# Remaking the loads, the norms' engine, the last batch's path and the value step's place in a fused attention and expert block

## The edit

- More matmuls of zeros at the start (12 for 8), during the first norm (5 for 2) and in places of pairs 1 to 3 (3 for 2), and 2 new ones in the last batch's path.
- The fetch of batch 0's stacked rows is cut in two (pairs 2 and 3, then 4 to 7); ScalarE instead of VectorE copies the second half of pair 1's stacking.
- The experts' weights get their identity in eight additions over pairs 5 to 12 instead of one in pair 1; the scaled weights of batch 3 are made at pair 33.
- Except for the first and last norm, GpSimd also normalizes (four operations after its Newton steps); the output projection moves from (6, 1) to (6, 2).
- The value step stands between the two score groups of a place.
- GpSimd masks the odd experts of batches 0 and 1; VectorE masks all 8 of batch 2, into 8 buffers, and they are fed a few places later. After the last places, the last norm ends right where it began, batch 2's result goes through the value bank ahead of batch 3's gate, and batch 3's experts are filled one expert to a bank, picked with predicated copies and added to x in two halves.

```diff
-    FILL_START, FILL_NORM, FILL_AFTER, FILL_PLACE = 8, 2, {"norm1": 3, "key": 2}, 2
+    FILL_START, FILL_NORM, FILL_AFTER, FILL_PLACE = 12, 5, {"norm1": 3, "key": 2}, 3
+    FILL_BACK = 2
...
-            (5, 2): [("attn", 1)], (6, 1): [("outproj", 1)],
-            (7, 0): [("expert_back", 2)]}
+            (5, 2): [("attn", 1)], (6, 2): [("outproj", 1)], (7, 0): [("expert_back", 2)]}
+    SIDE_LAST = {(8 * B, 0): [("gate", B - 2)], (8 * B, 2): [("gate_onehot", B - 2)], (8 * B + 1, 2): [("ew_rows", 0)],
+                 (8 * B + 5, 2): [("attn", B - 1)], (8 * B + 6, 1): [("outproj", B - 1)],
+                 (8 * B + 8, 0): [("norm2", B - 1)], (8 * B + 8, 1): [("gate", B - 1)]}
...
-    FEED_LAST = {(4, 1): 0, (4, 2): 1, (5, 1): 2, (6, 0): 3, (6, 2): 4, (7, 0): 5, (7, 1): 6, (7, 2): 7}
-    BY_POOL = {(b, e) for b in range(B - 1) for e in ([4, 7] if b < B - 2 else [4, 5, 6, 7])}
+    FEED_LAST = {(5, 0): 0, (5, 1): 1, (5, 2): 2, (6, 1): 3, (6, 2): 4, (7, 0): 5, (7, 1): 6, (7, 2): 7}
+    MASK_LAST = {(8 * B + 4, 0): range(0, 4), (8 * B + 4, 2): range(4, 8)}
+    BY_POOL = {(b, e) for b in range(B - 2) for e in range(1, E, 2)}
...
-    LAST = 8 * (B + 1) + 7 + 1
+    LAST = 8 * B + 9
...
@@ fetch_parts (SyncE)
-                first = EARLY if b == 0 else 0
-                for par in range(2):
...
+                for first, n, sem in ((EARLY, EARLY, stacked_early), (2 * EARLY, PAIRS - 2 * EARLY, stacked[0])) \
+                        if b == 0 else ((0, PAIRS, stacked[b % 2]),):
+                    for par in range(2):
...
@@ newton_steps (GpSimd)
-                last.then_inc(rstd_ready, 1)
+                name, b = NORMS[n]
+                src = x_sb[:, b, :, :] if name == "norm1" else x1[:, b % 2, :, :]
+                pool.wait_ge(side_filled, USE[NORMS[n - 1]] + 1)
+                for t in range(TT):
+                    last = nc.gpsimd.tensor_scalar(normed[:, t, :], src[:, t, :], meanvar[:, t, 0:1],
+                                                   rstd[:, t:t + 1], ALU.subtract, ALU.mult)
+                last.then_inc(norm_done, 1)
...
-                    if (g, k) == (1, 0):
+                    if k == 1 and 5 <= g < 5 + E:
...
-                        nc.gpsimd.tensor_tensor(ew_sb[:, :, :], ew_in[:, :, :],
-                                                ident_sb[:, :].unsqueeze(1).broadcast_to([128, E, 128]), ALU.add)\
+                        nc.gpsimd.tensor_tensor(ew_sb[:, g - 5, :], ew_in[:, g - 5, :], ident_sb[:, :], ALU.add)\
...
@@ TensorE, each place
                 scores(g, k, 0)
-                scores(g, k, 1)
                 if value_step(g, k):
                     values(*value_step(g, k))
+                scores(g, k, 1)
...
+                if (g, k) == BACK_LAST:
+                    pe.wait_ge(e_emptied, B - 1)
+                    pe.wait_ge(v_emptied, NP // 2)
+                    turned(v_bank, lambda t: backT[:, 128 * t:128 * t + 128], ident_sb[:, :]).then_inc(back_filled, 1)
+                    keep_clock(FILL_BACK, a_bank[0])
...
-            for i in range(2 * TT):
...
-                half, t = divmod(i, TT)
-                nc.tensor.matmul(ALL_BANKS[i][:, :], h2T[:, (B - 1) % 2, 128 * t:128 * t + 128],
-                                 ew_gated[:, 4 * half:4 * half + 4, :].rearrange("p e d -> p (e d)"),
-                                 start=True, stop=True).then_inc(all_filled, 1)
+            for e in range(E):
...
+                for t in range(TT):
+                    last = nc.tensor.matmul(ALL_BANKS[e][:, 128 * t:128 * t + 128],
+                                            h2T[:, (B - 1) % 2, 128 * t:128 * t + 128], ew_gated[:, e, :],
+                                            start=True, stop=True)
+                last.then_inc(all_filled, 1)
...
@@ ScalarE, batch 0's stacking (and VectorE's copy of pair 1 is gone)
+                        for at in (0, R_HALF) if k else (0,):
+                            nc.scalar.activation(stack[at:at + R_HEAD, k * T:k * T + T],
+                                                 PLACE_BANKS[2 * k + s][at:at + R_HEAD, :], ACT.Copy)\
+                                .then_inc(placed_by_act, 1)
...
@@ VectorE, end
-            for half in range(2):
-                for first in range(0, TT, 2):
-                    dve.wait_ge(all_filled, TT * half + first + 2)
-                    for e in range(4):
-                        for t in (first, first + 1):
...
-                            nc.vector.scalar_tensor_tensor(
-                                out=result[:, t, :], in0=ALL_BANKS[TT * half + t][:, D * e:D * e + D],
-                                scalar=choice[:, t, 4 * half + e:4 * half + e + 1], in1=before,
-                                op0=ALU.mult, op1=ALU.add).then_inc(selected, 1)
+            for e in range(E):
+                dve.wait_ge(all_filled, e + 1)
...
+                    nc.vector.copy_predicated(picked[:, :, :], choice[:, :, e:e + 1].bitcast(i32).broadcast_to([128, TT, D]), got)\
+                        .then_inc(selected, 1)
...
+            for first in range(0, TT, 2):
+                nc.vector.tensor_tensor(final[:, first:first + 2, :], picked[:, first:first + 2, :],
+                                        x1[:, (B - 1) % 2, first:first + 2, :], ALU.add).then_inc(final_added, 1)
```

More of the change, by code:

```diff
@@ L94, in adaln_block @@
     LAST_VALUE = (len(VALUES) - 1, VALUES[-1][-1][0])
+    BACK_LAST = (8 * B + 8, 0)
     def value_step(g, k):
@@ L116, in tasks @@
             found.append(("maxima", g // 2 - 1))
+        if g >= 8 * B:
+            return found + SIDE_LAST.get((g, k), [])
         for name, ahead in SIDE.get((g % 8, k), []):
             b = g // 8 - ahead
-            if b == B - 1 and name == "gate_onehot" or b >= B - 2 and name == "expert_back":
-                continue
             if 0 <= b < B and not (ahead == -1 and b == 0):
                 found.append((name, b))
-        if (g, k) == (8 * B + 8, 1):
-            found.append(("expert_back", B - 2))
         return found
     PLACES = [(-1, 0)] + [(g, k) for g in range(LAST) for k in range(3)]
-    BY_DVE = {"heads_back", "outproj", "gate", "expert_back"}
+    BY_DVE = {"ew_rows", "heads_back", "outproj", "gate", "expert_back"}
     USES = [t for p in PLACES for t in tasks(*p)]
@@ L218, in adaln_block @@
         chosen = sb("chosen", [128, E, T], bf16)
-        masked = sb("masked", [D, 4, T])
+        masked = sb("masked", [D, E, T])
         result = sb("result", [128, TT, D])
+        picked = sb("picked", [128, TT, D])
+        final = sb("final", [128, TT, D])
         scratch = nc.dram_tensor("parts_scratch", [B, 2, 128, NPROD, T], bf16).ap()
@@ L269, in adaln_block @@
         wo_ready = sem("wo_ready")
-        ew_ready = sem("ew_ready")
         all_filled = sem("all_filled")
         selected = sem("selected")
+        back_filled = sem("back_filled")
+        back_added = sem("back_added")
+        final_added = sem("final_added")
         rsqrt_begun = sem("rsqrt_begun")
-        rstd_ready = sem("rstd_ready")
         norm_done = sem("norm_done")
@@ L308, in masked_count @@
             n = MASKS[pool].index((b, e))
-            return (masked_by_pool if pool else masked_by_dve), n + 1, n % 2 + 2 * pool
+            return (masked_by_pool if pool else masked_by_dve), n + 1, (e if b == B - 2 else n % 2 + 2 * pool)
         def fed_before(b, e):
+            if b == B - 2:
+                return E * b
             mine = MASKS[(b, e) in BY_POOL]
@@ L350, in fetch_parts @@
                 sp.wait_ge(parts_stored[s], 16 * len(RUNS) * (b + 1))
-                first = EARLY if b == 0 else 0
-                for par in range(2):
[L353 to L357, removed]
+                for first, n, sem in ((EARLY, EARLY, stacked_early), (2 * EARLY, PAIRS - 2 * EARLY, stacked[0])) \
+                        if b == 0 else ((0, PAIRS, stacked[b % 2]),):
+                    for par in range(2):
+                        at = R_HALF * par
+                        src = scratch[b, s, 64 * par + DH * first:64 * par + DH * (first + n)]
+                        sp.dma_start(st[at:at + R_HEAD, first * T:(first + n) * T]
+                                     .rearrange("r (j t) -> r j t", t=T), src.rearrange("(j d) n t -> (d n) j t", d=DH))\
+                          .then_inc(sem, 16)
             rows(0)
@@ L405, in _ @@
                         sp.dma_start(out[n].rearrange("(t p) d -> p t d", p=128), result[:, :, :]).then_inc(stored, 16)
+                if (g, k) == BACK_LAST:
+                    sp.wait_ge(back_added, 1)
+                    sp.dma_start(out[B - 2].rearrange("(t p) d -> p t d", p=128), result[:, :, :]).then_inc(stored, 16)
             for first in range(0, TT, 2):
-                sp.wait_ge(selected, 4 * TT + 4 * first + 8)
+                sp.wait_ge(final_added, first // 2 + 1)
                 sp.dma_start(out[B - 1].rearrange("(t p) d -> p t d", p=128)[:, first:first + 2, :],
```

(111 more changed lines are left out.)

14 lines of the change are left out of this document (4 added, 10 removed).

## The program it belongs to

```python
# x (4, 512, 128), 16 heads of width 8, 8 experts, c (4, 128)
mod = (silu(c) @ wmod).reshape(4, 6, 1, -1)
sa, ca, ga, sb, cb, gb = (mod[:, i] for i in range(6))
ga = (2 * (ga >= 0) - 1) * maximum(abs(ga), 0.25)      # gb likewise
h = layernorm(x) * (1 + ca) + sa
q, k, v = heads(h @ Wq.T), heads(h @ Wk.T), heads(h @ Wv.T)
scores = einsum('bhqd,bhkd->bhqk', q, k) / sqrt(8) + alibi_and_causal_bias
x = x + ga * (merge(softmax(scores) @ v) @ Wo.T)
h = layernorm(x) * (1 + cb) + sb
onehot = one_hot(argmax(einsum('bsh,eh->bse', h, gate_w)), 8)
moe = h + einsum('bsef,bse->bsf', einsum('bsh,efh->bsef', h, expert_w), onehot)
out = x + gb * moe
```

## Where the time went without the edit

| | |
|---|---|
| time, median of 3 runs (lowest to highest) | 261.74 us (260.09 to 264.49) |
| the profiled execution's own time, its span | 261.02 us, 258.9 us |
| mean granted clock of TensorE | 0.913 of full speed |
| busy in 46 to 80 us | PE 27.36, DVE 29.51, ACT 23.66, POOL 14.28 of 34 us |
| busy in 120 to 160 us | PE 36.71, DVE 32.72, ACT 25.34, POOL 19.42 of 40 us |
| busy in 235 to 259 us | PE 14.02, DVE 14.34, ACT 1.46, POOL 1.62 of 24 us |

### Its profile

One profiled execution on the slowest core, in us unless ns is written; L12 is line 12 of the kernel. 1 busy time (PEld: TensorE's weight loads), 2 busy tenths in 40 slices (PEclk: granted clock), 3 DMA queues, 4 the chain that ended last, 5 costly groups with the idle time before them and its releaser, 6 DMA issues.

```text
span 258.9 us, 6353 instructions
## 1 busy us (share of the span) xinstructions
PE 207.7 (80%) x2171; PEld 107.6 (42%) x2171; DVE 191.5 (74%) x816; ACT 133.8 (52%) x269; POOL 87.1 (34%) x169
## 2 busy tenths in 40 slices
PE   5684969699788878686899998789998878884891
PEld 1431422345344344453444545545445444441640
DVE  1758696968997867689989687999997860428366
ACT  7133011658667866356686564597565659610200
POOL 1001134713352861244338732423313333603000
PEclk9679597858999997898899999999999999999689
DMA  5929990697000266600403963104000011200011
GB/s 165 185 102 258 214 127 4 178 192 122 4 3 4 106 125 176 90 3 3 165 3 124 185 142 45 43 5 166 2 4 0 4 44 76 92 0 0 3 41 41
DMA packets 16591, 20.99 MB, mean 81 GB/s; under 512 B 1816, under 2 KB 13488, under 8 KB 16048
## 3 DMA queue, kind: packets, MB, share of 16 engines
q1 hardware_dynamic: 16560, 20.59, 34.3%
HBM read 13.08 MB, written 7.36 MB: 79 GB/s over the span
## 4 chain that ended last, share of the span: by engine, by line
PE 50%; DVE 22%; ACT 11%; issue 9%; DMA 4%; POOL 1%; SPq 1%; DVEq 0%; ACTq 0%
PE v_bank L668 11%; PE b_bank L627 8%; PE e_bank L515 7%; DVE scored L951 7%; PE side L501 6%; ACT probs L803 5%; PE a_bank L617 4%; DVE normed L898 3%; PE side L537 2%; DMA q_stack<-maxT 2%; DMA parts_scratch<-parts 2%; PE side L565 2%; PE side L560 2%; PE side L542 2%; DVE stats L865 2%
## 5 line engine op out<-in xcount | busy, mean ns | idle before, releaser
L951 DVE CUSTOM_DVE_ANT_0 scored<-a_bank,causal_sb 128x512 bf16<-128x512 f32 (+3 forms) x256 | 111.4, 487 | 24.0 <-PE a_bank L617 23.1
L803 ACT ACTIVATE probs<-b_bank 128x512 f32<-128x512 f32 x178 | 84.9, 524 | 34.8 <-PE b_bank L627 34.1
L627 PE MATMUL b_bank<-q_stack,k_stack 63*128 63x128 bf16 (+2 forms) x414 | 56.3, 254 | 17.7 <-DVE maxima L951 10.0
L617 PE MATMUL a_bank<-k_stack,q_stack 54*128 54x512 bf16 (+3 forms) x256 | 60.4, 325 | 6.7 <-DVE maxima L951 5.9
L457 POOL TENSOR_SCALAR_AFFINE_SELECT probs<-probs 128x512 f32<-128x512 f32 x64 | 39.3, 636 | 68.3 <-ACT probs L803 68.3
L668 PE MATMUL v_bank<-probs,v_aug 128*32 128x128 f32 (+1 forms) x1024 | 53.1, 317 | 0.1
L627 PEld LDWEIGHTS b_bank<-q_stack,k_stack 63*128 63x128 bf16 (+1 forms) x414 | 25.8, 98 | 55.0 <-ACT probs L803 30.9
L668 PEld LDWEIGHTS v_bank<-probs,v_aug 128*32 128x32 f32 x1024 | 24.0, 111 | 13.8 <-issue 7.9
L515 PE MATMUL e_bank<-masked,ew_sb 128*128 128x512 f32 x48 | 26.4, 635 | 1.1 <-DVE masked L1019 0.6
L617 PEld LDWEIGHTS a_bank<-k_stack,q_stack 54*128 54x128 bf16 x256 | 18.9, 97 | 15.3 <-DVE maxima L951 8.9
L951 DVE DVE_READ_ACCUMULATOR2_ANT maxima<- 128x1 f32 x256 | 21.2, 83 | 0.0
(11 more groups left out here) (127 smaller groups left out, 254.1 us busy)
## 6 DMA issues: line engine op xcount, KB each, us to landing
parts_scratch<-parts SPq DMA_DIRECT2D x8, 384.0 KB, 2.9
chosen<-onehot_scratch SPq DMA_DIRECT2D x3, 1024.0 KB, 4.3
q_stack<-parts_scratch SPq DMA_DIRECT2D x6, 384.0 KB, 5.7
k_stack<-parts_scratch SPq DMA_DIRECT2D x6, 384.0 KB, 5.7
parts_scratch<-parts SPq DMA_DIRECT2D x8, 256.0 KB, 3.5
parts_scratch<-parts SPq DMA_DIRECT2D x8, 128.0 KB, 4.1
q_stack<-maxT SPq DMA_DIRECT2D x64, 2.0 KB
out<-result SPq DMA_DIRECT2D x3, 256.0 KB, 2.5
```

The costliest lines, as they stand in the source:

```text
L617: return nc.tensor.matmul(a_bank[(6 * g + 2 * k + h) % AB][:, at:at + keys], q_stack[b % 2][lo:lo + R_MAX, q0:q0 + 128], k_stack[b % 2][lo ...
L627: return nc.tensor.matmul(bank_of_b(6 * g + 2 * k + h)[:, at:at + cols], k_stack[b % 2][lo:hi, k0:k0 + 128], q_stack[b % 2][lo:hi, q0:q0 + ...
L803: nc.scalar.activation(probs[:, u % 2, 2 * (g % 2) + par, P_AT[k]:P_AT[k] + WIDTH[k]], bank_of_b(n)[:, 0:WIDTH[k]], ACT.Exp).then_inc(b_em ...
L951: last = nc.vector.tensor_tensor_reduce(out=scored[:, n % 4, at:at + keys], in0=a_bank[n % AB][:, at:at + keys], in1=causal_sb[:, T - keys:T],
```

## Forecast, written ahead of the run

Three stretches with different limits: start, pipeline (mostly bound by TensorE) and the last batch's serial path. Gains of 3.5, 3 and 6 us sum to 12.5 us, giving 249.2 us, 8 in 10 between 243 and 256.5.

## Timing with the edit

The edit cost 8.7% of the run time.

The kernel after takes 285.8 us (median of four runs, 282.45 to 288.67), the kernel before 262.65 us beside it: a ratio of 1.087, with a 95% interval of 1.071 to 1.104. It was forecast at 249.2 us. Medians here are over all runs of a kernel, but each ratio compares fast runs alone: a run over 1.5% above the fastest of the same kernel is left out of it.

What follows compares the result with a forecast made beforehand.

Steps and rivals of the forecast that it cites:

- VectorE's relief: Pipeline, 46 to 205 us: VectorE sheds six norms' last step (about 1.1 us) and four masks; part of the 3 us.
- the term of 3 us for the middle: 46 to 205 us: TensorE idle 17.7 us ahead of bank b, 10.0 for VectorE's maxima; mostly TensorE-bound, so 3 us gained.
- the way to the other side: GpSimd's norms stall TensorE, split score groups meet unemptied banks; 6 us each, 267 us; slower by over 2%: 0.04.
- the start: Start: VectorE loses pair 1's copies (0.69 us the first) and 2.07 us on a tiny neg_max; 3.5 us gained.
- the last path: Last batch's serial path after the last norm: 1.2 + 1.1 + 2.6 us, perhaps 1 from the clock; counted as 6 us.
- the product and the transposes that no longer stand in line: After the last norm: masked expert product (1.23 us) and batch 2's transposes (1.11 us) leave the line; 1.2 + 1.1 us.
- the expert matmuls: Last path: first three took 4.01 us at clock 0.84; with TensorE fed during the norm perhaps 1 us back.
- That last term: Behind the last matmul: only one 512-column pick and two 256-column additions remain, 1.3 us against 3.9; 2.6 us gained.
- The loss by batch 2's masks: Last path: batch 2's eight masks queue on VectorE ahead of the last heads, losing some gain; no size given.

## Looking back

### Why the prediction was wrong

**The main cause.** The change put work of GpSimd into TensorE's path, and it put the value step where it keeps TensorE longer at its lower clock. With GpSimd's masks alone put back the kernel took 272.9 us for 285.8; with the value step alone put back, 276.5 us; with the norms' last step alone put back on VectorE, 282.7 us; with all three put back, 261.2 us, which is the time before (ratio 0.998, 0.993 to 1.003). So of the loss about 13 us are the masks, 7 to 9 us the value step (7.3 beside the other two) and 3 to 4 us the norms. The norms' share alone is less than the runs of the kernel after lie apart (282.5 to 288.7 us); beside the masks it is 4.4 us (272.9 to 268.5), clear of that. By stages of the profiled executions, the kernel after was 6.7 us ahead when pair 4 began, lost 37.7 us from there to the exponentials of the last pair, where the forecast had a gain of 3, and won 5.3 behind them.

**VectorE's relief was counted as a gain.** The prediction took four masks and six norm steps off VectorE and counted 3 us between 46 and 205 us, because TensorE had waited 10.0 us there for maxima. That wait did shrink (to 4.9 us in the same stretch, and from 10.0 to 7.0 over the whole span). What was left out is where the work went. The masks of experts 1 and 3 now stood in GpSimd's queue behind the splits of queries and keys, and TensorE waited 3.65 and 3.24 us for them and ran at half its clock in part of what followed: pairs 19 and 20 took 24.7 us, and 13.3 us with the masks as before. The failed step is the term of 3 us for the middle: the prediction asked which engine was relieved, not what stood ahead of the moved work in the other engine's order, and put the wait for the masks at nothing. VectorE's mask costs 0.68 us, GpSimd's 1.16 us; but it came late by its place in the queue, behind 4.15 us in which GpSimd stood waiting for ScalarE, the three steps of the split and two selections, more than by its own 1.16 us.

**Normalizing on GpSimd was named as the way to the other side, and was the smaller part.** The prediction put it at a few microseconds per batch and 6 us in all. The four operations took 3.1 us for VectorE's 1.1 (0.79 us each for 0.34, which overlap), and TensorE waited 9.9 us for them and 2.7 for the two norms left on VectorE; in the kernel before it had waited 8.9 us for VectorE's steps in all. Back on VectorE the time fell by only 3.1 us, and TensorE then waited 5.6 us for VectorE's step instead. The Trainium skill's GPSIMD Engine Reference, section Engine selection, puts GpSimd at about twice VectorE's time for operations with two inputs and calls those with one input roughly line-rate. The mask with two inputs comes near that (1.7 times); the normalizing, with one input of 128 columns, does not (2.3 times), and there the measurement decides.

**The value step went the wrong way.** Placing it between the score groups was expected to space the requests to VectorE and ScalarE and so to help. In the kernel before, that edit alone cost 2.4% (0.7 to 4.2%), and nearly all of it in the last places, where VectorE gets few new scores or none: from the first exponentials of pair 27 to those of pair 31 it took 25.0 us for 17.6, at a granted clock of 0.50 for 17.1 us where the kernel before ran at 1.00. The failed step here is that the prediction weighed this order by waits alone: it spoke of the clock for the start and the last path, and not for the middle. That the loss goes with a longer stay at the half level is shown in three pairs of kernels (34 us against 10, 24 against 10, 17 against none in the last pairs); why this order keeps the clock low is not settled.

**The start was forecast to give 3.5 us and gave nothing that lasts.** Pair 4 began 6.7 us earlier, more than forecast. How much of that is the start's own edits is not settled: with the value step alone moved in the kernel before, pair 4 already began 4.6 us earlier (42.1 for 46.7). With only the start and the last path of the change kept, 6.5 us of lead at pair 4 were 1.2 us at pair 17, and 3.5 of the 5.3 us went between pairs 14 and 17: TensorE ran from 105 to 125 us at a mean clock of 0.57, for 0.83 before. With the masks, the norms and the value step put back, a lead of 6.0 us at pair 4 was a lag of 6.1 at the exponentials of the last pair, with half-level stretches at 104 to 121, 162 to 172 and 210 to 220 us; before, there was none between 125 and 240 us. So this kernel ends where the kernel before does (a span of 257.8 us for 258.9), in spite of the last path's gain. The step that failed is to carry a lead through a pipeline to its end unpaid; what sets off these stretches is not shown.

**The last path was forecast to give 6 us, and gave 5.** From the transposes of the last norm to the end it was 13.9 us for 19.0. For the product and the transposes that no longer stand in line 2.3 us were counted and 2.4 came; for the expert matmuls 1 and 1.05, with the clock at 1.00 for 0.84; behind the last matmul 2.6 and 1.8. That last term was mis-sized by its reading: 3.9 us were counted from 252.44 us on, but the eighth matmul ended at 253.28, so only 3.37 stood behind it, and 1.55 do now. The loss by batch 2's masks was named and not subtracted (1.2 + 1.1 + 2.6 + 1 is 5.9, for the 6 counted). The term was right in the main, and it was small beside what the middle lost. The picks took 0.73 us each and kept up with the matmuls.

**The range.** It ended at 256.5 us; the way to the other side was put at 267 us, with a chance of 0.04 for slower by over 2%. That way named two of the three parts that cost, normalizing on GpSimd and the split score groups, and not the masks, which cost the most. It counted waits and no change of clock: TensorE's time at the half level rose from 45 to 90 us, and the same work takes longer there (pairs 19 and 20: 17.8 us of TensorE's busy time at a mean clock of 0.79, 13.3 at 1.00).

Left open: whether the output projection's later place costs anything. With it put back beside the norms and the masks, four runs lay between 256.6 and 269.3 us; with the value step put back too, between 256.3 and 265.7.

### What to carry to other kernels

When work moves to an engine that is idle two thirds of the time, read that engine's queue at the very place: what stands ahead of the moved piece there, and which engine waits for it. Where TensorE is the engine that ends up waiting, add to the wait the slower stretch that follows, by rows at the half level. An order of matmuls that looks better for the engines behind TensorE went here with longer stretches at TensorE's lower clock, so such an order is worth trying alone before it goes into a larger change.

### What the runs showed of the hardware

In the kernel after, TensorE stayed at its half level, 1.2 GHz, for 34 us on end (225 to 259 us) while it was busy 29.79 of them. In front of that stretch it had been busy without a pause at the full level from 215 to 222 us, and then 1.44 of 3 us, waiting for VectorE's maxima (1.32 us) and for a result (0.73 us). With scores together and values behind them, and nothing else changed, it came back to the full level after 10 us. With the norms and masks put back, the two orders differed in the same way, 10 us at the half level for 24. And one and the same kernel can run at different clocks: with the norms, masks and the projection's place put back, runs of 256.6 and 269.3 us had mean granted clocks of 0.931 and 0.866.
